# Four PSUM banks in place of two for the projection and AV products of the later sequences

## The diff under test

In the second to fourth sequence the units take turns on four banks: the two halves of ps_u, then ps_t0 and ps_t1 read as 32-bit floats. A unit waits for the eviction of the unit four places ahead, and the first four of a sequence for none. ScalarE still evicts the even units and VectorE the odd ones. The first sequence is left as it was.

```diff
--- before.py
+++ after.py
@@ -100,6 +100,7 @@
 KINDS = ("K", "V", "Q", "AV", "AL", "AR")
 UNITS = [[x for x in steps if x[1] in KINDS] for steps in STEPS]
 NU = len(UNITS[0])
+assert NU % 4 == 0
 UNIT = [{x: n for n, x in enumerate(units)} for units in UNITS]
 
 TBANKS = [(i + 8) // 8 for i in range(NT)]
@@ -191,6 +192,12 @@
             if j < 2:
                 return ps_s[:, j * 1024 + c0: j * 1024 + c0 + n]
             return ps_u[:, c0: c0 + n]
+
+        def unit_bank(s, n):
+
+            if s and n % 4 >= 2:
+                return ps_t[n % 2][:].bitcast(F32)
+            return ps_u[:, (n % 2) * 512:(n % 2 + 1) * 512]
 
         s_const = sem("consts")
 
@@ -421,8 +428,11 @@
                         if kind == "AR" and n == 0:
 
                             gate_up(s, 0, 0, 0)
-                        if nun >= 2:
+
+                        if s == 0 and nun >= 2:
                             e.wait_ge((s_ua, s_uv)[b], (nun - 2) // 2 + 1)
+                        elif s and nun >= s * NU + 4:
+                            e.wait_ge((s_ua, s_uv)[b], (nun - 4) // 2 + 1)
                         if kind == "K" and n == 0 and s == 0:
                             banks_done(e, ln_bank(s * NT + 4 * g + 3) + 1)
                         if kind == "V" and s == 0:
@@ -433,7 +443,7 @@
                                 e.wait_ge(s_cva, 2)
                             elif kind in ("K", "Q"):
                                 e.wait_ge(s_cvp, (3 if kind == "K" else 7) + n)
-                        bank = ps_u[:, b * 512: b * 512 + 512]
+                        bank = unit_bank(s, nun)
                         if kind in ("AV", "AL", "AR"):
 
                             a0, a1 = {"AV": (0, 512), "AL": (0, 256), "AR": (256, 512)}[kind]
@@ -576,7 +586,7 @@
                             dst = unit_out(g, kind, n)
                             a0 = 256 if kind == "AR" else 0
                             a1 = 256 if kind == "AL" else 512
-                            e.copy(dst, ps_u[:, 0 + a0: 0 + a1]).then_inc(s_ua, 1)
+                            e.copy(dst, unit_bank(s, nun)[:, a0:a1]).then_inc(s_ua, 1)
                         nun += 1
                 for hf in range(2):
                     f = s * 2 + hf
@@ -700,7 +710,7 @@
                             dst = unit_out(g, kind, n)
                             a0 = 256 if kind == "AR" else 0
                             a1 = 256 if kind == "AL" else 512
-                            e.tensor_copy(dst, ps_u[:, 512 + a0: 512 + a1]).then_inc(s_uv, 1)
+                            e.tensor_copy(dst, unit_bank(s, nun)[:, a0:a1]).then_inc(s_uv, 1)
                         nun += 1
                 for hf in range(2):
                     f = s * 2 + hf
```

## The program it belongs to

```python
def reference(x, w_qkv, w_out, b_out, w_gate, w_up, w_down):   # x: (32, 2048, 1024)
    xn = layernorm(x)
    q, k, v = split(einsum('bnd,ed->bne', xn, w_qkv), 3)       # 512 wide each, one head
    sim = einsum('bid,bjd->bij', q, k) * 512 ** -0.5
    attn = softmax(where(causal, sim, -max))
    a = einsum('bnd,od->bno', einsum('bij,bjd->bid', attn, v), w_out) + b_out
    gate = einsum('bsd,hd->bsh', xn, w_gate / 127)             # 3072 wide
    up = einsum('bsd,hd->bsh', xn, w_up / 127)
    return x + a + einsum('bsh,dh->bsd', silu(gate) * up, w_down / 127)
```

## Baseline

| | |
|---|---|
| time, median of 3 runs | 2971.43 us (2776.63 to 3329.01) |
| profiled execution, its own time | 2779.01 us |
| its span (slowest of 8 cores) | 2777.5 us (cores 2768.9 to 2777.5) |
| granted TensorE clock, mean of each core | 0.993 to 0.996 |
| TensorE (PE) busy | 2703.7 us |
| VectorE (DVE) busy | 763.8 us |
| ScalarE (ACT) busy | 415.1 us |

### Its profile

The page is one execution under the profiler, slowest core; times in us unless marked ns, Lnnn a source line. Parts: engine busy times, 40 slices in busy tenths (PEclk is TensorE's granted clock), DMA queues, the critical chain, the costliest instruction groups (busy, mean ns, idle before and its releaser), DMA issues.

```text
span 2777.5 us, 33252 instructions; the slowest of 8 cores (2768.9 to 2777.5 us)
## 1 busy us (share of the span) xinstructions
PE 2703.7 (97%) x13096; PEld 1262.2 (45%) x13096; DVE 763.8 (27%) x1031; ACT 415.1 (15%) x526; POOL 65.1 (2%) x119
## 2 busy tenths in 40 slices
PE   6799999999999999999999999999999999999998
PEld 2355444444445444444444544444444454444443
DVE  3442311223243331122324333122333421101110
ACT  3431110110022110011012211011102211001100
POOL 3000000000000000000000000000000000000000
PEclk9999999999999999999999999999999999999999
DMA  9997633343313453343512254424350223142422
GB/s 248 114 121 147 202 124 139 113 141 125 122 20 53 147 191 124 115 138 102 174 68 35 65 182 156 143 96 146 101 192 19 40 68 125 58 151 87 126 74 86
DMA packets 159895, 324.94 MB, mean 117 GB/s; under 512 B 65696, under 2 KB 65792, under 8 KB 158464
## 3 DMA queue, kind: packets, MB, share of 16 engines
q1 hardware_dynamic: 139440, 240.96, 28.7%
q0 software_dynamic: 14256, 59.82, 9.9%
q10 hardware_dynamic: 6048, 22.02, 2.4%
HBM read 295.70 MB, written 52.48 MB: 125 GB/s over the span
## 4 chain that ended last, share of the span: by engine, by line
PE 94%; issue 2%; DVE 2%; ACT 1%; DMA 1%; another core or an unknown queue 0%; SPq 0%; DVEq 0%; ACTq 0%; POOL 0%; POOLq 0%
PE ps_s L371 32%; PE ps_s L495 18%; PE ps_u L371 16%; PE ps_u L495 6%; PE ps_s L398 4%; PE ps_u L446 4%; PE ps_u L459 4%; PE ps_u L450 3%; PE ps_u L454 3%; PE ps_s L487 3%; PE ps_u L487 1%; DMA kv<-w_qkv 0%; DVE mx L659 0%; DVE mx L661 0%
## 5 line engine op out<-in xcount | busy, mean ns | idle before, releaser
L495 PE MATMUL ps_s<-kv,wd_buf 128*128 128x512 bf16 x2304 | 505.1, 379 | 0.0
L371 PE MATMUL ps_s<-xn_fm,wu_buf 128*128 128x512 bf16 x2048 | 462.9, 379 | 0.0
L371 PE MATMUL ps_s<-xn_fm,wg_buf 128*128 128x512 bf16 x2048 | 462.9, 379 | 0.0
L495 PEld LDWEIGHTS ps_s<-kv,wd_buf 128*128 128x128 bf16 x2304 | 225.4, 98 | 271.9
L371 PEld LDWEIGHTS ps_s<-xn_fm,wu_buf 128*128 128x128 bf16 x2048 | 200.2, 98 | 240.7
L371 PEld LDWEIGHTS ps_s<-xn_fm,wg_buf 128*128 128x128 bf16 x2048 | 200.2, 98 | 240.7
L711 DVE SCALAR_TENSOR_TENSOR kv<-ps_s,sil_buf 128x1024 bf16<-128x1024 f32 x128 | 156.8, 1225 | 517.8 <-PE ps_s L371 517.3
L588 ACT ACTIVATE sil_buf<-ps_s 128x1024 bf16<-128x1024 f32 x128 | 130.9, 1023 | 1099.7 <-PE ps_s L371 1099.6
L371 PE MATMUL ps_u<-xn_fm,wg_buf 128*128 128x512 bf16 x1024 | 231.5, 379 | 0.0
L371 PE MATMUL ps_u<-xn_fm,wu_buf 128*128 128x512 bf16 x1024 | 231.5, 379 | 0.0
L734 DVE SCALAR_TENSOR_TENSOR res<-ps_s,bias,res 128x1024 f32<-128x1024 f32 x48 | 61.6, 1284 | 471.4 <-PE ps_s L495 471.4
(11 more groups left out here) (84 smaller groups left out, 1305.2 us busy)
## 6 DMA issues: line engine op xcount, KB each, us to landing
wg_buf<-scr_g SPq DMA_DIRECT2D x192, 256.0 KB, 3.0
wu_buf<-scr_u SPq DMA_DIRECT2D x192, 256.0 KB, 2.8
wd_buf<-scr_d SPq DMA_DIRECT2D x64, 768.0 KB, 4.4
res<-x_t SPq DMA_DIRECT2D x64, 512.0 KB, 3.9
out<-res POOLq DMA_DIRECT2D x64, 512.0 KB, 3.8
x_stage<-x_in SPq DMA_DIRECT2D x50, 512.0 KB, 4.5
x_stage<-x_t ACTq DMA_DIRECT2D x42, 512.0 KB, 4.4
scr_g<-w_gate POOLq DMA_DIRECT2D x6, 1024.0 KB, 72.1
```

What stands on the lines that cost most here:

```text
L371: mm = e.matmul(pair(j, th * 512, 512), buf[:, (hb % 4) * 1024 + dc * 128: (hb % 4) * 1024 + dc * 128 + 128], xn_fm[:, dc * T + t0: dc * T ...
L495: mm = e.matmul(pair(ob % 3, th * 512, 512), wd_buf[:, (n % 3) * H + hc * 128: (n % 3) * H + hc * 128 + 128], h_ap(hc, th * 512, 512), sta ...
```

## Expected

TensorE, busy 97% of the span, was taken to bound the kernel. Eviction waits of 10.0 us less 3 for DMAs and 1 for exponentials gave 6 us, from 2776.6 to 2771 us, range 2763 to 2781 us.

## Measured

Change in run time: -0.49%.

The change made the kernel 0.5% faster: the ratio of after to before is 0.9951, with a 95% interval of 0.9938 to 0.9964. Undisturbed executions took 2761.8 to 2764.4 us against 2775.0 to 2776.9 us; the medians of all runs, 2763.98 us over six and 2874.16 us over six, also hold executions in which a whole die ran slower, and those are left out of the ratio.

A forecast was written before the change was run, and what follows sets the result against it.

The forecast's parts named there:

- The waits for evictions are worth the 10.0 us that are recorded: Three attention stages past 700 us: TensorE's waits ending with a ps_u eviction, 7.7 + 1.2 + 1.1 = 10.0 us, would go.
- The waits in the middle of a stage come back in full: Mid-stage Q or AV waits of 0.4 us for ScalarE's copy: fully regained, as the next score's exponential is already done.
- The wait at AL2 comes back only by a third, since AR0 then waits for the transposing DMA: Third AL product's 1.53 us wait: about 0.5 of 1.5 us gained per stage, 3 us given back in all.
- Perhaps 1 us turns into waits for exponentials: Three attention stages: perhaps 1 us more of the 10.0 us gain would become TensorE waits for exponentials.
- The 3.6 us of waits for exponentials and DMAs stay: Past 700 us: 3.6 us of TensorE waits ending with an exponential or transposing DMA would be left by the change.
- The strongest way to a slower time: Exponentials and transposing DMAs met every step: all 10.0 us given back, 1 us more per 12 row groups, about 2789 us.

## Afterwards

### Why the prediction was right and where it was wrong

(A unit is one K, Q, V or AV product of the attention stage; a group is 512 rows of a sequence; AL and AR are the left and right halves of the last group's AV products, AR0 the first unit that needs the last 128 rows of probabilities, AL2 the third AL unit. The stretch runs from the first K product of the second sequence to the end and leaves the first sequence out; its figures are medians of the eight cores. An instruction fetch is a packet of 16 KB on the DMA queue that the profile calls instruction.)

The sign was right and so was the place: a gain inside the attention stages of the second to fourth sequence, with no change of the work. The size was half of the measured one. The prediction took 10.0 us of waits for evictions, gave back 3 us to DMAs and 1 us to exponentials, and came to 6 us and 2771 us. Measured were 2764 us, inside the range of 2763 to 2781 us, and by the ratio a gain of 13.6 us (0.49% of 2776 us; 10 to 17 us by its interval). Of this, 12.2 us lie in the stretch, which went from 2034.0 to 2021.8 us. What failed is the sum, in four places that all erred to the same side: the waits for evictions were worth 2.8 us more than their recorded length, 1.3 us less went back to DMAs, 1 us less to exponentials, and a DMA wait of 1.3 us that was to stay went. 6 us and these 6.4 us make the 12.4 us found matmul by matmul below.

**The main cause** is that a product no longer waits for the eviction of the product two places ahead, at 15 places. In the stretch of the slowest core this gave 12.8 of the 14.1 us that came back before 1.7 us were lost again. That it is the depth and not the place of the banks is shown: with the four banks kept and the wait put back to two places, the kernel took 1.0005 times the time before (0.9994 to 1.0015), its stretch was 2034.1 us, and the same 15 waits of 10.0 us were back. The Trainium skill, page "Perfetto Trace Analysis", section "Optimizing Tensor Performance", has independent groups of matmuls rotate through PSUM banks so that an eviction overlaps the next group. The trace agrees for the overlap, 10.0 us of waits gone; rotation with the wait kept as it was brought nothing.

Point by point:

- **The waits for evictions are worth the 10.0 us that are recorded.** This term was mis-sized: they are worth 12.4 us. The idle time of the profile begins at the recorded end of the last matmul, which stands 0.16 us after the point where the next could have started (379 ns recorded, 216 ns of cadence). Each of 15 waits hides that much, 2.4 us in all. AL2 began 1.70 us sooner where 1.53 us of idle had been recorded. Three stalls of 0.14 us, which have no record at all, add 0.4 us.
- **The waits in the middle of a stage come back in full.** This was right: each of the twelve, recorded with 0.25 to 0.80 us, came back with its whole length, and 0.16 us more.
- **The wait at AL2 comes back only by a third, since AR0 then waits for the transposing DMA.** The mechanism was right: AR0 came to wait 0.43, 0.46 or 0.47 us for the transposing DMA in each sequence, and with a product of 3.45 us of the feed-forward part moved ahead of AR0 these waits were gone. The size was off: 1.7 us given back, not 3 us. The DMA took 4.35 us in the chain of the kernel after, where the prediction took 5.05 us from another DMA of the kernel before, one with an instruction fetch inside it; the DMA in question itself, issued at 883.80 us in the kernel before, landed 4.3 us later, at 888.1 and not at 888.9 us. And what was gained at AL2 was 1.70 us, not 1.53. With the depth given to the AL products alone the stretch fell by 3.3 us, 1.1 us in each sequence, against the 0.5 us of the prediction.
- **Perhaps 1 us turns into waits for exponentials.** None did: 2.2 us in three waits before and after.
- **The 3.6 us of waits for exponentials and DMAs stay.** Not quite: a wait of 1.4 us for the transposing DMA ahead of the third group's AV products, in the second sequence, went, and 1.3 us were gained. A wait of 1.07 us or more was there in all 28 cores, of seven profiled kernels, in which an instruction fetch started 1.8 to 3.1 us into that DMA, and in none of the other 28. It isn't an effect of the eviction waits as such: with only six units of a sequence at depth four the eviction waits were gone and this wait of 1.3 us was still there, at a stretch of 2023.6 us.
- **The strongest way to a slower time**, with exponentials and DMAs met at every step, did not come: from 700 us on TensorE met three exponentials, as before, and three DMAs, 3.6 us in all.

Compared matmul by matmul in the slowest core of each run, the sum is then 10.0 + 2.4 + 0.4 + 1.3 - 1.7 = 12.4 us of 12.6 us. The 1 us between this and the 13.6 us of the ratio is well inside the ratio's interval; thirteen later executions of the kernel before had a median of 2775.7 us, 12 us above the kernel after. The first sequence, which the change leaves as it was, adds scatter: the first K product of the second sequence started at 735.9 to 743.1 us in the cores of one execution before and at 734.6 to 741.0 us after, and nothing is read from that.

What stays open is what moves the instruction fetch. In the three kernels with depth four at every unit it started in none of 24 cores between 0.05 and 4.6 us after the DMA's issue; in the four with depth two at most or all units it started 1.8 to 3.1 us after it in 28 of 32 cores. Twelve instructions more on TensorE's queue did not bring it back. So the 1.3 us came with the change, but how is not shown.

### What to carry to other kernels

When TensorE's idle time is read from a profile, add to each stall the overlap of two matmuls (recorded length less cadence, here 0.16 us): many short waits cost more than the list says. It can be enough to give a buffer's depth to the few products that stand behind a long operation of the evicting engine: here six units of a sequence brought 10.4 of the 12.2 us, and 1.3 of the rest hung on an instruction fetch. For the length of a transfer, read the transfer in question: another one of the same stage, of fewer packets, took 0.8 us longer here. Before a wait is taken away or work is moved, name what the engine meets next: AR0 met a DMA, and the product of the feed-forward part that was moved ahead of it had been the cover of a copy.

### What the runs showed of the hardware

- A 128x512 bf16 matmul is recorded with 379 ns and starts every 216 ns in a stream, so a stall of up to 0.16 us between two matmuls isn't recorded as idle; three stalls of 0.14 us were not recorded here.
- One instruction fetch of 16 KB, 0.9 to 1.3 us on its DMA engine in the cores before, came with a longer transposing DMA of 1568 packets: the last packet ended 4.17 to 4.71 us after the issue in the 28 cores with a fetch 1.8 to 3.1 us into it and 3.18 to 3.52 us in the other 28, and TensorE waited 1.07 to 1.93 us against 0.54 us at most. A transposing DMA of 2080 packets took 5.2 to 5.6 us to land with a fetch inside it and 4.3 us in the same cores without. That the one causes the other is read from this coincidence and from the hole in the DMA's activity; no run forced it.
- A transposing DMA of the same size took 3.7 us to land in one kernel and 5.1 us in another, so the duration of one such DMA is a poor estimate of another.
